# The beginning of the last stage in another order: loads, the atoms' softmax, routing, casts and splits

**Profiler page.** How to read it: one execution, slowest core, us unless ns; L and a number is a source line. 1 busy time by engine, 2 the same in 40 slices (tenths; PEclk the granted TensorE clock), 3 DMA queues, 4 the chain that set the end, 5 groups by cost and what they waited for, 6 DMA issues and landing times. The chain is left out here.

```text
span 1752.6 us, 27171 instructions
## 1 busy us (share of the span) xinstructions
PE 1575.9 (90%) x8895; PEld 1250.1 (71%) x8896; DVE 991.2 (57%) x2336; ACT 825.5 (47%) x1787; POOL 379.9 (22%) x404
## 2 busy tenths in 40 slices
PE   8999996997639999888878987998999999999897
PEld 7677563875528888665635866876888988888665
DVE  4467235344555544322576353657777787777476
ACT  4677242433324555302675343446655656555443
POOL 3300020211066665574101211231000000000000
PEclk8999976998859999856999998999999999999899
DMA  3000120152615555433000115330000000000200
GB/s 132 13 13 1 61 93 10 45 124 47 251 69 162 169 170 167 127 105 115 1 0 14 41 37 133 89 103 20 19 1 18 18 18 18 2 16 0 48 0 24
DMA packets 56171, 109.34 MB, mean 62 GB/s; under 512 B 9937, under 2 KB 37457, under 8 KB 54458
## 3 DMA queue, kind: packets, MB, share of 16 engines
q1 hardware_dynamic: 45874, 82.10, 14.7%
q0 software_dynamic: 9168, 25.05, 5.0%
q10 hardware_dynamic: 1040, 1.05, 0.2%
HBM read 89.39 MB, written 18.78 MB: 62 GB/s over the span
## 5 line engine op out<-in xcount | busy, mean ns | idle before, releaser
L1740 POOL DMA_INDIRECT h_modulated<-l1f_rows,ln_rstd x127 | 120.3, 947 | 77.7 <-PE bank L1807 71.0
L2888 ACT ACTIVATE l_mem<-bank 128x129 f32<-128x129 f32 x240 | 66.5, 279 | 114.7 <-PE bank L2714 114.6
L2604 POOL COPY l_sg<-l_keys 128x512 f32<-128x512 f32 x32 | 24.6, 768 | 375.5 <-DVE l_keys L3001 375.5
L1820 PE MATMUL bank<-l1f_up,l1f_wt 128*128 x508 | 104.6, 329 | 0.0
L2714 PE MATMUL bank<-l_dr,l_nkt 128*128 128x129 f32 x480 | 100.0, 293 | 1.3 <-DVE l_dr L3046 0.7
L2726 PE MATMUL bank<-l_mem,l_sg 128*128 128x129 f32 x480 | 95.3, 289 | 1.9 <-ACT l_mem L2888 0.5
L2627 PE MATMUL bank<-h_modulated,l_wo 128*128 128x128 f32 x512 | 92.1, 283 | 0.6 <-DVE h_modulated L2985 0.6
L3046 DVE SCALAR_TENSOR_TENSOR l_dr<-bank,l_inv,l_v 128x128 f32<-128x128 f32 x240 | 84.3, 351 | 8.5
L1834 PE MATMUL bank<-l1f_down,ln_rstd 96*128 x254 | 87.4, 426 | 0.1
L1863 PE MATMUL bank<-l1f_wt,ln_square 128*128 128x128 f32 x256 | 69.9, 429 | 16.2 <-DMA ln_square<-l1f_y_rows,l1f_back_at 14.7
L342 ACT ACT_TABLE_LOAD x10 | 12.8, 1283 | 149.8 <-PEq L88 149.8
(11 more groups left out here) (617 smaller groups left out, 4373.9 us busy)
## 6 DMA issues: line engine op xcount, KB each, us to landing
l1f_y_rows<-h_modulated SPq DMA_DIRECT2D x127, 128.0 KB
l1f_up<-in_l1f_up SPq DMA_DIRECT2D x8, 1536.0 KB
l_w<-in_l_w SPq DMA_DIRECT2D x9, 768.0 KB, 4.4
l1f_down<-in_l1f_down SPq DMA_DIRECT2D x4, 1536.0 KB, 23.0
wmod<-in_wmod SPq DMA_DIRECT2D x3, 1536.0 KB, 11.4
l2e_w<-in_l2f_win SPq DMA_DIRECT2D x14, 256.0 KB, 2.8
l_w<-in_l_wqk SPq DMA_DIRECT2D x8, 256.0 KB, 2.8
l0m_w<-in_l0f_win SPq DMA_DIRECT2D x8, 256.0 KB, 2.7
```

Of the source, the lines that this page charges most:

```text
L1740: pool.indirect_dma_start(xg[:, i % GETS], None, table, bass.IndirectOffsetOnAxis(ap=listing[:, i:i + 1], axis=0)).then_inc(got[i % GETS], 16)
L1820: last = pe.matmul(k.bank[:, UP + i % 2, 0:2 * F], xt[:, i % 2, b], up[:, bass.ds(owner_reg[i], 1), b, :], start=(b == 0), stop=(b == DB - 1))
L2888: act.activation(mem[:, a, (n + 1) % 2, 0:W1], k.bank[:, MEM + a, 0:W1], ACT.Identity).then_inc(s["mem_copied"], 1)
```

**Starting point.**

| what | value |
|---|---|
| median of 3 runs | 1747.94 us (1747.81 to 1749.88) |
| profiled execution, its own time | 1754.33 us |
| its span | 1752.6 us |
| TensorE busy | 1575.9 us (90%) |
| VectorE busy | 991.2 us (57%) |
| ScalarE busy | 825.5 us (47%) |
| share of the chain that ended last: loop's TensorE lines L3256 and L3243 | 2% each |
| the stage's first load issued | 1634.61 us from the span's start |
| first product of its loop | 1669.88 us |
| last write of x_stream in it starts | 1745.91 us |

**Computes.**

```python
h = _layernorm(x, axis=-1) * (1 + cb) + sb
...
xt = x.reshape(-1, H)
logits = jnp.clip(xt @ gate_w.T, -50.0, 50.0)
top_w, top_idx = jax.lax.top_k(logits, TOP_K)          # TOP_K = 2
rw = jax.nn.softmax(top_w, axis=-1)
deltas = jax.nn.softmax(expert_atom_weights, axis=-1) @ atoms
weighted = deltas * jax.nn.sigmoid(importance)
rows = mask_idx // H
cols = mask_idx % H
vals = jnp.einsum('tk,tks->ts', rw, weighted[top_idx])
xg = xt[:, cols]
contrib = jax.ops.segment_sum((xg * vals).T, rows, num_segments=H)
out = xt @ W.T + contrib.T
```

**Change tried.** The loads start with the expert weights of the atoms, and atoms and indices come last; importance and atoms have semaphores of their own. The gates' products start when half of h is there. The atoms' softmax goes into the normalisation, between centring and scaling, on both VectorE and ScalarE. VectorE does the routing before it casts the columns and splits h; ScalarE casts h after the routing's exponential. TensorE does dense product 1, two products of the atoms and dense product 2 ahead of the weights' transposes. Of the four low parts of the values, the first is made before the loop, the other three after units of the loop's first pair.

```diff
@@ -3132,7 +3132,7 @@
              "rt_ready", "rt_copied", "ea_shifted", "ea_exp", "ea_ready", "eat_ready", "eat_copied", "imp_ready",
              "delta_ready", "values_ready", "pick_made", "put_made", "up_ready", "copied", "gated", "hi_ready",
              "lo_ready", "summed", "done", "h_hi_ready", "h_split", "zeroed", "eat_zeroed", "val_hi_ready",
-             "val_split", "rt_split")
+             "val_split", "rt_split", "imp_in", "atoms_in")
     s = {n: k.sem("l3f_" + n) for n in names}
     with ExitStack() as ctx:
         def sb(n, shape, dt=F32):
@@ -3167,15 +3167,15 @@
         with nc.Block() as block:
             @block.sync
             def _(sp):
+                sp.dma_start(ea[:], d["l3f_ea"]).then_inc(s["ea_in"], 16)
                 sp.dma_start(gw[:], d["l3f_gw"].rearrange("(b p) n -> p b n", p=P)).then_inc(s["w_in"], 16)
                 sp.dma_start(wt[:], d["l3f_w"].rearrange("(b p) n -> p b n", p=P)).then_inc(s["w_in"], 16)
-                sp.dma_start(ea[:], d["l3f_ea"]).then_inc(s["ea_in"], 16)
-                sp.dma_start(atoms[:], d["l3f_atoms"]).then_inc(s["ea_in"], 16)
                 sp.wait_ge(s["zeroed"], 1)
                 for at in COPIES:
-                    sp.dma_start(imp[at:at + E], d["l3f_imp"]).then_inc(s["ea_in"], 16)
+                    sp.dma_start(imp[at:at + E], d["l3f_imp"]).then_inc(s["imp_in"], 16)
+                sp.dma_start(atoms[:], d["l3f_atoms"]).then_inc(s["atoms_in"], 16)
+                sp.dma_start(idx_s[:], d["l3f_idx_s"]).then_inc(s["idx_in"], 16)
                 sp.dma_start(idx[:], d["l3f_idx"].to_broadcast([P, N])).then_inc(s["idx_in"], 16)
-                sp.dma_start(idx_s[:], d["l3f_idx_s"]).then_inc(s["idx_in"], 16)
 
             @block.gpsimd
             def _(pool):
@@ -3190,9 +3190,10 @@
             @block.tensor
             def _(pe):
                 norm.on_tensor(pe)
-                norm.wait(pe)
                 pe.wait_ge(s["w_in"], 32)
                 for t in range(TT):
+                    if t % (TT // NCH) == 0:
+                        norm.wait(pe, t // (TT // NCH))
                     for b in range(DB):
                         last = pe.matmul(k.bank[:, 0, t * E:(t + 1) * E], k.h[:, b, tile(t)], gw[:, b, :],
                                          start=(b == 0), stop=(b == DB - 1))
@@ -3206,24 +3207,27 @@
                                   start=(b == 0), stop=False, skip_group_check=True)
 
                 def deltas(n):
+                    if n == 0:
+                        pe.wait_ge(s["atoms_in"], 16)
+                        pe.wait_ge(s["shifted"], 1)
                     if n >= 2:
                         pe.wait_ge(s["values_ready"], n - 1)
                     pe.matmul(k.bank[0:K3, n % 2, :], eat[:], atoms[:, chunk(n)], start=True, stop=True
                               ).then_inc(s["delta_ready"], 1)
 
-                dense(0)
                 pe.wait_ge(s["ea_ready"], 1)
                 pe.transpose(k.bank[0:A, 1, 0:E], ea[:], k.ident[0:E, 0:E]).then_inc(s["eat_ready"], 1)
+                dense(0)
                 dense(1)
+                pe.wait_ge(s["eat_copied"], 1)
+                deltas(0)
+                deltas(1)
+                dense(2)
                 pe.wait_ge(s["weights_ready"], 1)
                 for t in range(TT):
                     last = pe.transpose(k.bank[0:K3, 2 + t // 4, (t % 4) * P:(t % 4 + 1) * P], m3[:, t, :],
                                         k.ident[:])
                 last.then_inc(s["rt_ready"], 1)
-                pe.wait_ge(s["eat_copied"], 1)
-                deltas(0)
-                deltas(1)
-                dense(2)
                 deltas(2)
                 deltas(3)
                 dense(3)
@@ -3271,24 +3275,26 @@
 
             @block.scalar
             def _(act):
-                norm.on_scalar(act)
-                norm.wait(act)
-                for c in range(NCH):
-                    act.activation(h_hi[:, :, chunk(c)], k.h[:, :, chunk(c)], ACT.Identity
-                                   ).then_inc(s["h_hi_ready"], 1)
+                def exponential_of_atoms(act):
+                    act.wait_ge(s["ea_shifted"], 1)
+                    act.activation(ea[:], ea[:], ACT.Exp).then_inc(s["ea_exp"], 1)
+
+                norm.on_scalar(act, exponential_of_atoms)
                 act.preload_act_table(ACT.Sigmoid)
-                act.wait_ge(s["ea_in"], 80)
+                act.wait_ge(s["imp_in"], 48)
                 act.activation(imp[:], imp[:], ACT.Sigmoid).then_inc(s["imp_ready"], 1)
-                act.preload_act_table_set(EXP_LN)
-                act.wait_ge(s["ea_shifted"], 1)
-                act.activation(ea[:], ea[:], ACT.Exp).then_inc(s["ea_exp"], 1)
-                act.wait_ge(s["shifted"], 1)
-                act.activation(p[:], p[:], ACT.Exp).then_inc(s["probs_exp"], 1)
                 act.wait_ge(s["eat_ready"], 1)
                 act.wait_ge(s["eat_zeroed"], 1)
                 for at in COPIES:
                     last = act.activation(eat[:, at:at + E], k.bank[0:A, 1, 0:E], ACT.Identity)
                 last.then_inc(s["eat_copied"], 1)
+                act.preload_act_table_set(EXP_LN)
+                act.wait_ge(s["shifted"], 1)
+                act.activation(p[:], p[:], ACT.Exp).then_inc(s["probs_exp"], 1)
+                norm.wait(act)
+                for c in range(NCH):
+                    act.activation(h_hi[:, :, chunk(c)], k.h[:, :, chunk(c)], ACT.Identity
+                                   ).then_inc(s["h_hi_ready"], 1)
                 act.wait_ge(s["rt_ready"], 1)
                 act.activation(rt[:], k.bank[0:K3, 2:4, :].rearrange("p n q -> p (n q)"), ACT.Identity
                                ).then_inc(s["rt_copied"], 1)
@@ -3318,22 +3324,21 @@
 
             @block.vector
             def _(dve):
-                norm.on_vector(dve)
                 step = k.dve_chain
 
-                dve.wait_ge(s["ea_in"], 80)
-                step.link(dve, dve.tensor_reduce(est[:, 0:1], ea[:], AX.X, ALU.max))
-                dve.tensor_scalar(ea[:], ea[:], est[:, 0:1], None, ALU.subtract).then_inc(s["ea_shifted"], 1)
-
+                def softmax_of_atoms(dve):
+                    dve.wait_ge(s["ea_in"], 16)
+                    step.link(dve, dve.tensor_reduce(est[:, 0:1], ea[:], AX.X, ALU.max))
+                    dve.tensor_scalar(ea[:], ea[:], est[:, 0:1], None, ALU.subtract).then_inc(s["ea_shifted"], 1)
+                    dve.wait_ge(s["ea_exp"], 1)
+                    step.link(dve, dve.tensor_reduce(est[:, 0:1], ea[:], AX.X, ALU.add))
+                    step.link(dve, dve.reciprocal(est[:, 1:2], est[:, 0:1]))
+                    dve.tensor_scalar(ea[:], ea[:], est[:, 1:2], None, ALU.mult).then_inc(s["ea_ready"], 1)
+
+                norm.on_vector(dve, softmax_of_atoms)
                 dve.wait_ge(s["idx_in"], 32)
                 step.link(dve, dve.tensor_single_scalar(idx[:], idx[:], D - 1, ALU.bitwise_and))
                 step.link(dve, dve.tensor_single_scalar(idx_s[:], idx_s[:], 8, ALU.logical_shift_right))
-                dve.tensor_copy(colf[:], idx[:])
-                step.link(dve, dve.tensor_copy(rowf[:], idx_s[:]))
-                for c in range(NCH):
-                    dve.wait_ge(s["h_hi_ready"], c + 1)
-                    dve.tensor_tensor(h_lo[:, :, chunk(c)], k.h[:, :, chunk(c)], h_hi[:, :, chunk(c)].bitcast(F32),
-                                      ALU.subtract).then_inc(s["h_split"], 1)
 
                 dve.wait_ge(s["logits_ready"], 1)
                 step.link(dve, dve.tensor_scalar(p[:], k.bank[:, 0, 0:TT * E].rearrange("p (t e) -> p t e", t=TT),
@@ -3343,10 +3348,7 @@
                 step.link(dve, last)
                 step.link(dve, dve.tensor_tensor(m[:], p[:], over(v8[:, :, 1], E, 2), ALU.is_ge))
                 dve.tensor_tensor(p[:], p[:], over(v8[:, :, 0], E, 2), ALU.subtract).then_inc(s["shifted"], 1)
-                dve.wait_ge(s["ea_exp"], 1)
-                step.link(dve, dve.tensor_reduce(est[:, 0:1], ea[:], AX.X, ALU.add))
-                step.link(dve, dve.reciprocal(est[:, 1:2], est[:, 0:1]))
-                dve.tensor_scalar(ea[:], ea[:], est[:, 1:2], None, ALU.mult).then_inc(s["ea_ready"], 1)
+                dve.tensor_copy(colf[:], idx[:])
                 dve.wait_ge(s["probs_exp"], 1)
                 step.link(dve, dve.tensor_tensor(m[:], m[:], p[:], ALU.mult))
                 step.link(dve, dve.tensor_reduce(st[:, 0, :], m[:], AX.X, ALU.add))
@@ -3356,18 +3358,31 @@
                     last = dve.tensor_tensor(m3[:, :, at:at + E], m[:], over(st[:, 1, :], E, 2), ALU.mult)
                 last.then_inc(s["weights_ready"], 1)
                 dve.wait_ge(s["imp_ready"], 1)
-                for n in range(N // CH):
+
+                def weigh_values(n):
                     dve.wait_ge(s["delta_ready"], n + 1)
```

(24 more changed lines are left out.)

**After the run.** Run time stayed within half a per cent, down by 0.34%.

| | before | after |
|---|---|---|
| median of 8 runs each | 1747.88 us (1746.02 to 1754.73) | 1743.28 us (1741.06 to 1745.48) |
| ratio of after to before, 95% interval | | 0.9966 (0.9951 to 0.9982) |
| profiled execution, its own time; its span | 1754.33 us; 1752.6 us | 1741.06 us; 1739.3 us |
| first load of the last stage issued | 1634.61 us | 1628.22 us |
| first product of its loop | 1669.88 us | 1657.02 us |

The kernel is faster by 4.6 us in the medians; by the interval, 3.1 us to 8.6 us. The spans differ by 13.3 us, but the code ahead of the last stage is the same in both, and the stage begins 6.4 us earlier in the second trace all the same: what precedes it varies from execution to execution.

What follows compares the result with a forecast made beforehand. It took TensorE, then VectorE, to bound the way to the loop: 0.9 + 1.8 + 1.9 - 0.2 - 0.65 = 3.75 us saved, plus a little for the clock, giving 1744.0 us, from 1741.8 to 1746.2.

Steps and rivals of the forecast that it cites:

- The gates start on half of h: Start of the last stage: gates run while h's second half is normalised, so most of TensorE's 0.89 us wait goes.
- The delay that the exponential inside the normalisation brings to its end: In the normalisation: its end comes about 0.4 us later, hidden by the gates' first half.
- The wait for the atoms' softmax goes: Behind the first dense product: softmax is ready before the gates end, so TensorE's 1.78 us wait goes.
- not through the loads: Stretch before the loop: the way runs through TensorE and then VectorE, with no load on it; no size given.
- Three of four low parts leave VectorE's tail: Ahead of the loop: three low parts leave the tail, 3 x 0.62 = 1.87 us.
- the cast of the rows: Work added to the path by the change, put at about 0.17 us.
- The price in the first pair: Loop's first pair: three low parts of 0.62 us; one fits VectorE's 0.96 us gap, others delay a product about 0.65 us.
- Routing ahead of the casts is worth nothing more: Before the loop: routing then waits on TensorE, whose list of products is the same; no further gain.
- About 1 us more: Loop's start: TensorE, idle for a shorter time, may enter at the higher clock; about 1 us, a little counted.
- The way to a slower kernel: Behind the gates: lower clock may last on, costing about 6.5 us, giving 1750.7 us; chance of slower by over 0.2% 0.03.

**Why the prediction was right.**

The kernel took 1743.28 us, 4.6 us less than before, where 1744.0 us and 3.9 us less were predicted. The stage is read here from the issue of its first load to the start of its last write. The main cause is idle time taken off TensorE at the beginning of the stage: in two traces in which TensorE's clock was low in the same place only, the stage took 108.05 us before and 104.4 us after, 3.65 us less, and the waits of TensorE in it fell from 9.0 us to 5.5 us. The prediction added this up from the same waits, so it was right by its mechanism; one step of it was wrong all the same, and one was a guess.

- **The gates start on half of h.** 0.9 us was expected. They began 9.61 us behind the first load instead of 10.66 us, and with this part alone undone 1.2 us later. Right. The delay that the exponential inside the normalisation brings to its end, put at 0.4 us, was about 0.14 us: with the gates waiting for all of h they began at 10.80 us, and 10.66 us before the change.
- **The wait for the atoms' softmax goes.** 1.8 us was expected; the wait was 1.78 us and 1.51 us in two traces of before, and is gone. Right in size. But the place inside the normalisation isn't needed for it: with the softmax right behind the normalisation and the loads in the old order the stage stayed at 104.34 us.
- **The way runs through TensorE and VectorE, "not through the loads".** That was wrong for the kernel before. VectorE waited 1.55 us for the loads of the indices, and the work on them, the split of h and the first part of the routing stood ahead of the softmax's last instruction. In four traces in that order this wait was 1.19 us to 1.55 us, and the transpose of the softmax moved with it, from 19.32 us to 19.69 us behind the first load. The sum held because the change takes the softmax out from behind that work; what is left there has time while TensorE does dense products.
- **Three of four low parts leave VectorE's tail.** 1.9 us less 0.2 us for the cast of the rows was expected; the wait ahead of the loop fell from 3.37 us to 1.65 us, by 1.72 us. Right.
- **The price in the first pair.** 0.65 us was expected; TensorE now waits 0.56 us for a low part of the activations there, which VectorE makes later, and from the loop's first product to the last write about 0.8 us is lost. Right.
- **Routing ahead of the casts is worth nothing more, since TensorE's list is the same.** The first half is right: with casts and split put first again, the stage took 104.30 us. The reason is wrong: the change does reorder TensorE's list. With the old order of that list put back, TensorE waited 1.32 us for the weights, because ScalarE's copy, table load and exponential came behind a later transpose; chance hid it, since the lower clock behind the gates was missing in that trace, and the stage took 104.34 us. And with the softmax alone moved early in the kernel before, the transposes of the weights began 21.98 us behind the first load, against 22.08 us and 21.27 us without. So the gain seems to need the new list as well as the softmax's new place; how it divides between them is not shown, as the lower clock inside the gates weighs on the second of these traces.
- **The clock.** "About 1 us more" at the loop's start, of which a little was counted, was a guess that no row settled. The kernel before spent two more stretches at 1.2 GHz in one trace (the weights' transposes, 1.91 us instead of 1.04 us, and the loop's first products) and neither in another, and its stage took 111.30 us and 108.05 us. About 1.25 us of that is the loop's start, as guessed, 1.6 us the stretch around the transposes, which the prediction doesn't have, and 0.37 us the loads. After the change neither stretch was seen in either trace. With all four low parts put back ahead of the loop, its first products ran at 1.2 GHz again; the stage took 3.2 us more, and ten runs had a median of 1746.54 us. How often the kernel before meets these stretches isn't known, so how much of the 4.6 us is clock stays open, and that the total came within 0.7 us of the forecast is in part luck.
- **The way to a slower kernel** was that the lower clock behind the gates lasts on once the wait behind it is gone, at a price of 6.5 us. It didn't: in the trace after it ended within the dense products, at 1.00 from 1645.0 us on. But it is no longer hidden. Before, TensorE waited for the softmax behind it anyway; after, the first two dense products took 5.38 us together, where two of them took 3.70 us with the clock up. With a dense product between the gates, and no lower clock there, the stage took 102.54 us instead of 104.4 us.

The Trainium skill's page "TensorE: Matmul & The Clock Gate", section "Part 1: The HAM clock gate (the "warmup" mystery)", says that how many products of the same kernel run at the lower clock differs from run to run. The two traces of before, 0.50 and 1.00 in the same transposes, agree.

**What to carry to other kernels.**

Follow the engine on which a stage's path lies through its own list and ask of each bracket of idle time which piece of another engine's work stands in front of what it waits for; moving that piece into a gap later on was worth the wait less the gap's overflow, here 1.7 us less 0.8 us. Then ask what that engine itself had waited for: here the wait for a softmax was in part a wait for a load. Before a difference between two traces is explained, trace the same kernel twice and compare stretches at the same granted clock: here one program's stage differed by 3.25 us from itself, about 2.9 us of it by the clock, nearly as much as the change was worth. A slow stretch costs only where no wait behind it takes it up: the lower clock behind the gates cost almost nothing before the change and about 1.7 us after it. And when a wait has gone, look for the next one on the same engine: cutting up the gates and moving VectorE's tail took 3.2 us more from the stage.

**What the runs showed of the hardware.**

- In these traces the lower clock came often, not always, behind a long idle stretch. Behind 3.37 us or 3.81 us of idle time ahead of the loop the first products ran at 1.2 GHz in three traces of four; behind 1.65 us or less there in none of ten. In the weights' transposes it came once (0.50), in the trace in which TensorE had idled 1.78 us a little earlier, and not where it had idled 1.51 us (1.00).
- Gates with 8 columns each kept TensorE busy for 3.6 us, and behind them, or still inside them, the granted clock fell to about 0.53 in eleven traces of twelve; after the change the stretch costs about 1.7 us in the dense products. With a dense product between two halves of the gates it didn't fall in two traces of two; as it was also missing in one trace of the twelve, that it is the dense product which keeps the clock up is likely and not shown.
- The lower clock can begin inside the gates. In a program whose work up to there is that of the kernel before, they then took 5.07 us instead of 3.74 us.
